# A fused four-layer graph network: a new static plan of its steps on the engines, with weight loads moved relative to the attention weights' transposes

### What does this kernel compute?

```python
h = jnp.maximum(_layernorm(x, axis=-1), 0.0)
x = x + _L0_gnn_ref(h, adj, ...)      # s = 0, 1: softmax(h h^T) * adj, three projections, layer norm, relu
h = jnp.maximum(_layernorm(x, axis=-1), 0.0)
x = x + _L1_gnn_ref(h, adj, ...)      # s = 2: 12 heads, scores masked where adj == 0
h = jnp.maximum(_layernorm(x, axis=-1), 0.0)
x = x + _L2_gnn_ref(h, adj, ...)      # s = 3, 4: left and right scores, exp(u) * adj, layer norm, relu
h = jnp.maximum(_layernorm(x, axis=-1), 0.0)
x = x + _L3_gnn_ref(h, adj, ...)      # s = 5: 12 heads, adj added to the scores, projection Wo
```

```python
scores = jnp.einsum('bhqd,bhkd->bhqk', q, k) / jnp.sqrt(HD) + beta * adj_e
scores = jnp.where(adj_e > 0, scores, -9e15)
out = jnp.einsum('bhqk,bhkd->bhqd', jax.nn.softmax(scores, axis=-1), v)
```

### Which lines change?

The strings of all five engines are written anew: the order of steps, the PSUM banks of TensorE's steps, and the engine (VectorE, ScalarE or GpSimd) of the small movable ones (`xv cv xs zs eh el hll hrl hhl qw kw vw zg zo xb`). The steps themselves are the same ones. In s = 2, ScalarE's string had the load of weight 15 right after `qh.2.1` and those of 16 and 17 together after `zy.1.3`; now 15 comes before `ln.2.1`, 16 after `eh10.2.1` and 17 after `ln.3.1`. One memset by VectorE clears 64 columns of each PSUM bank at the start, and TensorE waits for it. The strings are cut here to their starts, their ends and the stretch around s = 2.

```diff
 SCHEDULE = {
     "sync": (
-        "ldx.0.1 ldx/0.0.0 lda.0.1 ldx/1.0.0 ldt.0.3 ldw.0.0 lda.0.2 ldx.0.2 ldw.1.0 ldt.0.1 ldb.0.0 lda.0.0 ldw.2.0 "
...
+        "ldx.0.1 ldx/0.0.0 ldx/1.0.0 lda.0.2 lda.0.1 ldt.0.1 ldw.0.0 ldw.2.0 ldb.0.0 ldw.1.0 ldx.0.2 lda.0.0 ldr.0.0 "
...
     "tensor": (
-        "T/0.0.0@01 T/1.0.0@01 T.0.1@23 u/0.0.0@4 hl/0.0.0@56 u.0.1@2 u/1.0.0@4 hl/1.0.0@56 hl.0.1@01 hr.0.0@34 T.0.2@01 "
...
+        "T/0.0.0@01 T.0.1@23 u/0.0.0@4 T/1.0.0@01 hl/0.0.0@56 u.0.1@2 u/1.0.0@4 hl/1.0.0@56 hl.0.1@01 hr.0.0@34 T.0.2@01 "
...
     "scalar": (
-        "zy.1.2 Ah.1.3 hlh.1.3 qh.2.0 wh.13.0 ln.2.1 wh.14.0 hrh.1.3 Th.2.1 sn0.2.0 ex02.2.0 eh02.2.0 ex00.2.0 sn1.2.0 "
-        "eh00.2.0 ex11.2.0 ex10.2.0 ex12.2.0 eh11.2.0 ex01.2.0 eh10.2.0 kh.2.1 ln.2.2 vh.2.0 qh.2.1 ldw.15.0 Th.2.2 "
-        "eh12.2.0 eh01.2.0 vh.2.1 zy.1.3 ldw.16.0 ldw.17.0 sn1.2.1 ex12.2.1 ex10.2.1 eh12.2.1 qh.2.2 sn0.2.1 eh10.2.1 "
-        "ex02.2.1 ex00.2.1 ldr.3.0 ln.2.3 ex11.2.1 Th.2.3 eh02.2.1 kh.2.2 rs.3.0 eh00.2.1 ex01.2.1 vh.2.2 ln.3.0 eh11.2.1 "
...
+        "Ah.1.3 qh.2.0 kh.2.0 ldw.15.0 ln.2.1 wh.13.0 hrh.1.3 Th.2.1 wh.14.0 sn0.2.0 ex01.2.0 ex02.2.0 eh02.2.0 ex00.2.0 "
+        "eh00.2.0 sn1.2.0 ex10.2.0 ex11.2.0 ex12.2.0 kh.2.1 eh12.2.0 eh01.2.0 eh11.2.0 ln.2.2 qh.2.1 Th.2.2 vh.2.0 vh.2.1 "
+        "zy.1.3 sn1.2.1 ex12.2.1 ex10.2.1 qh.2.2 eh10.2.1 ldw.16.0 sn0.2.1 ex00.2.1 ex02.2.1 ln.2.3 eh00.2.1 Th.2.3 "
+        "kh.2.2 ldr.3.0 ex01.2.1 eh01.2.1 vh.2.2 ln.3.0 ex11.2.1 eh11.2.1 qh.2.3 Th.3.0 rs.3.0 sn0.2.2 ex00.2.2 ex01.2.2 "
+        "kh.2.3 eh01.2.2 ex02.2.2 sn1.2.2 eh02.2.2 ex10.2.2 ex11.2.2 ex12.2.2 eh11.2.2 mlh.3.0 sn0.2.3 eh12.2.2 ex02.2.3 "
+        "eh02.2.3 ex00.2.3 mrh.3.0 ln.3.1 ldw.17.0 vh.2.3 sn1.2.3 Th.3.1 ex01.2.3 ex10.2.3 hhh.3.0 ue.3.0 eh10.2.3 "
...
@@ -652,6 +653,8 @@
             nc.vector.memset(power[:, 0, :], -0.5).then_inc(fills_ready, 1)
             nc.vector.memset(power[:, 1, :], 0.5).then_inc(fills_ready, 1)
             nc.vector.memset(power[:, 2, :], -1.0).then_inc(fills_ready, 1)
+
+            nc.vector.memset(psum[:, :, BANK - P // 2:BANK], 0.0).then_inc(psum_cleared, 1)
...
@@ -1177,6 +1180,7 @@
                 return nc.tensor.transpose(dst, src, ident[:, :])
 
             pe.wait_ge(ident_ready, 1)
+            pe.wait_ge(psum_cleared, 1)
             for kind, s, p, graphs, banks in steps_in("tensor"):
```

More of the change, by code:

```diff
@@ L349, in build @@
         stored = sem("stored")
+        psum_cleared = sem("psum_cleared")
         cleared, ident_ready, masks_ready, fills_ready = (sem("cleared"), sem("ident_ready"), sem("masks_ready"),
```

### What did one profiled run look like?

The page is one execution under the profiler, slowest core; times in us unless marked ns, Lnnn a source line. Parts: engine busy times, 40 slices in busy tenths (PEclk is TensorE's granted clock), DMA queues, the critical chain, the costliest instruction groups (busy, mean ns, idle before and its releaser), DMA issues.

```text
span 359.7 us, 9314 instructions; the slowest of 8 cores (354.9 to 359.7 us)
## 1 busy us (share of the span) xinstructions
PE 325.7 (91%) x3584; PEld 242.6 (67%) x3584; DVE 309.8 (86%) x1008; ACT 243.5 (68%) x531; POOL 204.7 (57%) x206
## 2 busy tenths in 40 slices
PE   0999999999999798299999999999999898979696
PEld 0766677676577576178778888788878685857454
DVE  3799989998989999579897967755789999999995
ACT  3683876664465877489999653656546698999950
POOL 4029436376738995347666435314354667797770
PEclk9999999999999899679999999999999999999999
DMA  7994216101400036909687420010000009186994
GB/s 181 300 318 130 67 67 194 70 3 22 132 3 0 3 59 122 196 22 138 94 126 156 89 66 2 2 46 1 2 2 0 2 5 139 39 120 99 163 153 176
DMA packets 57645, 31.55 MB, mean 88 GB/s; under 512 B 51712, under 2 KB 54272, under 8 KB 57600
## 3 DMA queue, kind: packets, MB, share of 16 engines
q1 hardware_dynamic: 55152, 21.91, 32.1%
q10 hardware_dynamic: 2448, 9.05, 9.0%
HBM read 16.79 MB, written 1.57 MB: 51 GB/s over the span
## 4 chain that ended last, share of the span: by engine, by line
PE 64%; DVE 15%; ACT 7%; DMA 6%; POOL 4%; issue 3%; SPq 1%; DVEq 0%; ACTq 0%
PE psum L1148 19%; PE psum L1149 18%; PE psum L1150 18%; DMA eT<-e 4%; PE psum L1177 4%; ACT scores L1116 4%; PE psum L1223 4%; DVE scores L937 3%; POOL e L638 3%; DMA stage_w<-weights 2%; DVE w_lo L659 2%; ACT e L997 1%; DVE hT L772 1%; DVE abs_h L945 1%; DVE p_lo L723 1%
## 5 line engine op out<-in xcount | busy, mean ns | idle before, releaser
L1148 PE MATMUL psum<-w_hi,hT 128*128 128x384 f16 x264 | 86.3, 327 | 2.5 <-DVE max_h L937 1.4
L1149 PE MATMUL psum<-w_lo,hT 128*128 128x384 f16 x264 | 86.2, 327 | 0.0
L1150 PE MATMUL psum<-w_hi,hT 128*128 128x384 f16 x264 | 86.1, 326 | 0.0
L1148 PE MATMUL psum<-hT,w_hi 128*128 128x256 f16 x288 | 80.1, 278 | 1.9 <-DVE hT L772 1.5
L1149 PE MATMUL psum<-hT,w_hi 128*128 128x256 f16 x288 | 79.9, 278 | 0.0
L1150 PE MATMUL psum<-hT,w_lo 128*128 128x256 f16 x288 | 79.8, 277 | 0.0
L1116 ACT ACTIVATE scores<-scores,max_h 128x128 f32<-128x128 f32 x192 | 59.7, 389 | 1.1 <-DVE abs_h L945 1.0
L638 POOL TENSOR_TENSOR e<-scores,e 128x512 f16<-128x512 f32 x39 | 45.9, 1191 | 25.3 <-ACT e L997 19.1
L571 POOL TENSOR_TENSOR rstd<-sigma,power 128x2 f32<-128x2 f32 (+1 forms) x33 | 23.8, 724 | 32.2 <-DVE sigma L691 30.8
L1148 PEld LDWEIGHTS psum<-w_hi,hT 128*128 128x128 f16 x264 | 25.8, 98 | 19.1 <-DVE max_h L937 1.6
L1150 PEld LDWEIGHTS psum<-w_hi,hT 128*128 128x128 f16 x264 | 25.9, 98 | 17.2 <-issue 0.2
(11 more groups left out here) (128 smaller groups left out, 875.7 us busy)
## 6 DMA issues: line engine op xcount, KB each, us to landing
stage_w<-weights ACTq DMA_DIRECT2D x13, 576.0 KB, 4.3
stage_w<-weights SPq DMA_DIRECT2D x6, 576.0 KB, 8.7
out<-work SPq DMA_DIRECT2D x8, 192.0 KB, 2.0
x_cur<-x SPq DMA_DIRECT2D x3, 384.0 KB, 8.4
row<-rows SPq DMA_DIRECT2D x1, 960.0 KB, 12.2
eT<-e SPq DMA_TRANSPOSE x48, 3.9
row<-rows SPq DMA_DIRECT2D x1, 576.0 KB, 10.0
row<-rows ACTq DMA_DIRECT2D x1, 576.0 KB, 4.4
```

The costliest lines, as they stand in the source:

```text
L1148: nc.tensor.matmul(dst, lhs[0], rhs[0], start=first, stop=False)
L1149: nc.tensor.matmul(dst, lhs[0], rhs[1], start=False, stop=False)
L1150: return nc.tensor.matmul(dst, lhs[1], rhs[0], start=False, stop=last)
```

### How fast was the old version?

| | |
|---|---|
| three runs | 361.6, 382.18, 382.48 us |
| the profiled execution | 361.5 us, span 359.7 us, the eight cores 354.9 to 359.7 us |
| TensorE busy | 325.7 us, 91% |
| VectorE busy | 309.8 us, 86% |
| ScalarE busy | 243.5 us, 68% |
| GpSimd busy | 204.7 us, 57% |
| `eT<-e` DMA transposes | 48, median 3.9 us from issue to landing |
| `stage_w<-weights` from ScalarE's queue | 13 of 576 KB, median 4.3 us from issue to landing |
| share of the chain that ended last | PE 64%, DVE 15%, ACT 7%, DMA 6%, POOL 4% |

### What was predicted before the run?

TensorE was taken to bound the kernel over most of the span, leaving only idle and lowered-clock time to win: 361.5 - 5.6 - 2 + 2.5 - 0.5 = 355.9 us. Predicted 356 us, 349 to 362.5 in 8 of 10 cases.

### Did it help?

Slower: a run takes 0.95% more time than it did.

The changed kernel takes 364.98 us (median; 364.04 to 366.3). Its ratio to the kernel before is 1.0095, with an interval from 1.0054 to 1.0135: about 3.4 us slower (0.0095 x 361.5), where 356 us was forecast.

The account below looks back on a forecast made before the run.

Parts of the forecast that it names:

- the stall between weight loads and transposes: Attention step 2, 120 to 150 us: weight loads and transposes hold each other up; spreading loads gives back about 5.6 us.
- a transpose of 10.42 us beside three weight loads: Attention step 2, starting at 140.77 us, between loads of weights 15, 16 and 17; a later transpose takes 4.86 us.
- VectorE becoming the limit: Attention step 2: VectorE, busy 28.2 of the 30 us before 150, soon bounds the stretch; part of 2.5 us given back.
- one load still falling among the second pair's transposes: Attention step 2: one 576 KB load still meets those transposes; the other part of the 2.5 us given back.
- its strongest way to the other side: The stall only moves, loads 16 and 17 each catching a transpose, plus two last-step waits: about 369 us; no own chance.
- two new waits of about 4 us: Last attention step: the new order adds two TensorE waits, and VectorE there has no slack; part of the 369 us case.
- slower by over 2%: Whole kernel: chance 0.07, against 0.57 for within 2% and 0.36 for faster by over 2%.
- 5.6 us of wait: Attention step 2: gain from shortening the long transpose from 10.42 to 4.86 us.
- 2 us of clock: 120 to 180 us: shorter TensorE waits spare clock, 3.0 and 3.6 us in two windows, partly idle; taken as 2 us.
- The one memset of PSUM: Kernel start: it runs while x is loading and costs nothing at the end.
- The last attention step: 320 to 340 us: work moved between VectorE and GpSimd gains at most about 1 us net, left at 0.5.

### Why was the prediction wrong?

**The main cause.** The prediction held that spreading the loads of weights 16 and 17 would end the stall between weight loads and transposes. It ended one and made another. The changed kernel issues the load of weight 17, 576 KB, at 181.34 us, while the third pair's last transposes of the attention weights are in flight. One of them then takes 8.92 us to land, TensorE waits 4.0 us for it, and its clock is 0.89 in the mean of 180 to 210 us. With that one load moved to 149 us, where no transpose is in flight, and nothing else changed, the transpose lands in 3.5 us, the wait is gone, and the kernel takes 359.44 us instead of 364.98: 5.5 us, more than the whole loss of 3.4 us against the kernel before. The same move made in a kernel with the old opening, with both times taken on one chip, gave 359.43 instead of 364.44 us.

**The mechanism was right.** The prediction read from a transpose of 10.42 us beside three weight loads that the two hold each other up. With only those three loads of the old kernel moved out of the transposes' way, its first pair's transposes land in 3.1 to 3.2 us on the slowest core (on core 4 one still took 5.0), and the kernel takes 358.17 us against 361.55.

**The step that failed: where the loads land in the new order.** The prediction charged 2.5 us in all for VectorE becoming the limit and for one load still falling among the second pair's transposes. It placed neither load against the others. Load 16 falls at 148.58 us, behind the first pair's last landing and ahead of the second pair's first issue at 157, and costs nothing that a run here shows. Load 17 stands behind `ln.3.1`, a name of the next layer step, but its place is still in the attention step: six names ahead of it stands `eh12.2.2`, the last of ScalarE's high parts for the third pair, and the transposes that wait for that pair's parts are in flight when it is issued. That it stands close to them could be read from the new string; how long it would hold them up could not. The prediction did name, as its strongest way to the other side, that the stall only moves, with two new waits of about 4 us in the last attention step beside it, together 369 us. It gave slower by over 2% a chance of 0.07 and let the range end at 362.5. The stall moved; the two waits did not come (the last attention step took 0.2 us less, below). The case in which the stall moves and costs what it did before had no place inside the range.

**The size of the gain was also too large.** The prediction counted 5.6 us of wait and 2 us of clock, less 2.5, so 5.1 us to be won in the stretch. With the loads of the old kernel moved and nothing else, 3.4 us were won. In the mean of eight cores the stretch gave back 1.6 us of busy time, near the 2 us put down to the clock, but only 1.5 us of idle time for the 5.6 us of wait. TensorE's waits for transposes did fall, on the slowest core from 7.4 to 1.3 us, but its wait for ScalarE's `work` rose from 11.9 to 13.8 us. The 10.42 us were also the slowest core's worst transpose: the total waits for transposes differ by core in the kernel before, from 3.2 us on core 4 to 7.4 us on core 1.

**The clock adds to the price.** In the changed kernel two cores waited about alike at the moved stall, 3.4 us on core 0 and 4.0 on core 4, and differ by 5.5 us in their spans. From core 0's waits between 120 and 215 us, and from the view of cores:

```profile
PE psum L1151 <- DMA eT<-e: 3.4, 1, 3.4
```

```profile
core 0: 357.5 us, clock 1.000
...
core 4: 363.0 us, clock 0.985
```

TensorE is busy 323.1 us on core 0 and 326.8 on core 4, so 3.7 of the 5.5 us are the same matmuls taking longer. Core 4's granted clock fell to the lower level (1.2 of 2.4 GHz) behind a stretch, 185 to 190 us, in which TensorE was busy 1.13 of 5 us, and again late. From the windows of core 4:

```profile
190.00:197.00 7.00, 6.84 (x72) 5.51 (x73) 3.96 (x14) 2.96 (x8) 4.30 (x4) 0.63 0.73 169
...
340.00:350.00 10.00, 8.14 (x70) 4.81 (x71) 7.00 (x30) 6.18 (x21) 7.19 (x6) 0.83 1.08 176
```

The first fall goes with the stall: with load 17 moved, 180 to 210 us is at 1.00 on core 4. Of the 4.9 us that the stall costs in the mean of eight cores, 3.6 are idle time and 1.3 are longer busy time. The late fall does not depend on the load: with load 17 moved it is gone from core 4 but stands on cores 6 and 7, at 0.83 from 330 to 340 us. And with load 17 moved core 4 is at 0.94 from 120 to 150 us, where the changed kernel had 1.00. Over the whole span, TensorE's busy time in the mean of eight cores falls only from 326.2 to 325.9 us. So most of the 5.5 us is the wait, and the clock's part differs by core. The metric takes the slowest core, so it takes one on which both prices are paid. The Trainium skill's page "TensorE: Matmul & The Clock Gate", in "Why this matters for your kernels", advises against idle gaps between bursts of matmuls because the engine drops back to half its clock. The trace agrees for seven of eight cores, whose clocks are 0.985 to 0.995, and core 0, at 1.000 in spite of its 3.4 us, shows that not every core pays.

**What the prediction left out: the opening.** The prediction looked at the first attention step and the last one alone. The changed order gives TensorE short waits in the first 75 us, 0.5, 0.4, 0.3 and 0.3 us on core 4, where the kernel before has none behind the start. They come to 1.5 us, and the changed kernel is 2.1 us behind by the end of cx.1.0 (80.6 against 78.5 us, mean of eight cores); where the rest goes was not traced. With the load of weight 17 at 149 us in both kernels compared, and the steps up to 58 us put back as they were in one, with the PSUM banks behind them chosen so that no step waits at the join, a lead of 2.0 us at 79 us was still 2.0 us at the last step. In time it was worth 0.7 us by the medians (358.86 against 359.54) and 1.4 by the ratios, with intervals that overlap; its size is not settled. Put back with a join that made TensorE wait 1.4 us, the old opening showed nothing either way (364.44 against 364.98 us with load 17 late, 359.43 against 359.44 with it early).

**What held.** The one memset of PSUM was forecast to cost nothing. It took 0.48 us on VectorE and ended at 1.56 us, and VectorE then sat idle 3.52 us until the first x was there:

```profile
1.08 0.48 DVE L657 MEMSET psum<- 128x512 f32 x1
5.09 1.48 DVE L675 BATCH_NORM_STATS2 stats<-x_cur 128x6 f32<-128x384 f32 x3 [3.52 <-DMA x_cur<-x]
```

The last attention step moved little, as forecast (0.5 us gained): the changed kernel is 4.0 us behind at cx.4.2, near the step's start, and 3.8 at the last step.

**The sum, measured.** The old stall ended: -3.4 us, as with its loads alone moved. The new one: +5.5. The opening: +0.7 (by the medians) to +2.0 (by the traces). Together 2.8 to 4.1, and 3.4 was measured. The parts come from different kernels, and how far they add up exactly wasn't tried.

### What carries over to other kernels?

When a static order is planned anew, lay every large load against every latency-bound transfer in the new order, and not only those that met in the old trace: here the place of one load of 576 KB in one string was worth 5.5 us, more than the 3.4 us that the five rewritten strings together cost. Look for who waits for the delayed transfer, since with load 17 moved the load of bias rows at 187.81 us, also of 576 KB, still met transposes of the fourth pair, one of which took 7.0 us to land, and TensorE was busy all 30 us from 180 to 210. A stretch in which TensorE is busy throughout, as it was there up to 270 us, has no idle time to absorb a delay, and the lead of 2.0 us from the opening passed through it whole.

### What did the runs show of the hardware?

A weight load on ScalarE's queue held up transposes on SyncE's. Beside the load of weight 17 two of them took 6.1 and 8.9 us to land, and 3.7 and 3.5 with that load moved. The other way is less sure: load 17 took 6.6 us beside them, where the median of such loads is 4.4, but load 16 took 5.5 us with no transpose in flight. From the views of the two loads in the changed kernel, 16 and then 17:

```profile
DMA to landing us min/median/max: 5.5/5.5/5.5
```

```profile
DMA to landing us min/median/max: 6.6/6.6/6.6
```

The Trainium skill's page "DMA: Bandwidth & Descriptors", in "Issuing engines are not separate DMA queues", says that transfers of different issuing engines run on the same 16 DMA engines and interleave. The trace agrees in that a load on one queue delays transposes on the other. The same page says in "Rules for kernel authors" that "A transpose next to ordinary DMAs needs nothing", which is said of ordering for correct data; in time it cost 5.5 us here.

Not every such meeting costs as much. On core 1 of the kernel before, the 576 KB load of bias rows at 188.72 us landed in 4.4 us, and the three transposes issued 1.2 to 4.4 us behind it landed so:

```profile
DMA to landing us min/median/max: 4.1/4.4/4.7
```

And transposes differ without any load: the first pair's in the changed kernel, with no load in flight, took 3.0 to 5.6 us on core 4. What decides between 4.7 and 8.9 us, the order of issue or something else, was not tried. No run here separates shared engines from anything else in the path of the two transfers.
